# Routing descent on VectorE alone, with q and k copied by ScalarE, weights normalised by GpSimd, and exponentials one window further ahead

## What was changed

- **Descent.** The scores are loaded a second time as 32 partitions x 32 for each row (`SD`). A step is now three VectorE instructions in a `Chain`: a minimum times 1/k with its row sum (64x32), a 32x32 transpose of that sum broadcast along the free axis, and a reduction of the transposed tile, which leaves the sum over 32 partitions in every one of them. TensorE has no part in it; only the last `w` and reference are spread to the 128-partition layout by one matmul with `pick`.
- **Places.** `step_at` holds lists. Descents go to `(x, 1)` of groups 7 to 20 and both halves of groups 21 to 23 (20 of them), then 6 to a window, and end in window 4. The search has its rounds of three halves each: compare, count, decide, from group 7 to group 20.
- **q and k.** All 24 groups are evacuated by ScalarE. q and k of block 1 are made from `Y`; those of block 0 from `h`, and GpSimd multiplies `r2` in afterwards, in place.
- **Windows.** GpSimd does the normalising products; VectorE keeps the reciprocals. Buffers `pr` and `sm` are three deep; scores run three windows ahead and exponentials two. In windows 0 to 4 the copy of the even transposes is ScalarE's as well.

```diff
-        step_at = dict(zip(places, steps))
+        halves = [("group", x, y) for x in range(7, NG) for y in two]
+        rounds = [("window", x, y) for x in range(NW) for y in range(5)]
+        step_at = {place: [] for place in halves + rounds}
+        for j in range(N_DIG + 1):
+            step_at[halves[3 * j]].append(("compare", j))
+            step_at[halves[3 * j + 2]].append(("count", j))
+            step_at[halves[3 * j + 3]].append(("decide", j))
+        descents = halves[1:28:2] + halves[28:] + [x for x in rounds for _ in range(2 if x[2] == 0 else 1)]
+        for n in range(N_DESC):
+            step_at[descents[n]].append(("descend", n))
+        assert descents[N_DESC - 1] < ("window", 5, 0)
+        for place, step in zip(rounds[25::2], [("level", 0)] + [("end", n) for n in range(4)]):
+            step_at[place].append(step)
...
+                sp.dma_start(SD[:, :], g["s_dram"].rearrange("r (a c) -> (r a) c", c=DC)).then_inc(s_rload, 16)
...
+                for x, dst in enumerate((qt, kt)):
+                    for n in range(HM):
+                        pool.wait_ge(s_e, 4 * x + n + 1)
+                        pool.tensor_tensor(dst[:, n, tok[0]], dst[:, n, tok[0]], r2[0][:, :], ALU.mult).then_inc(s_q2, 1)
+                pool.wait_ge(s_q2, 2 * HM)
+                for i in range(NW):
+                    for e in two:
+                        pool.wait_ge(s_rc, 2 * i + e + 1)
+                        pool.tensor_tensor(pr[:, i % 3, e, :, :], pr[:, i % 3, e, :, :],
+                                           sm[:, i % 3, e, :].rearrange("p (m o) -> p m o", o=1).to_broadcast([P, HM, WIN]),
+                                           ALU.mult).then_inc(s_pr, 1)
                 pool.wait_ge(s_ini, 2)
...
-                    if kind == "v":
+                    if kind == "v" or b:
...
                         else:
                             w_x = wq if kind == "q" else wk
-                            ins = pe.matmul(p_x[:, :], w_x[:, k, n * P:(n + 1) * P], h[b][:, k, :], start=(k == 0), stop=(k == DK - 1))
+                            ins = pe.matmul(p_x[:, :], w_x[:, k, n * P:(n + 1) * P], Y[:, k, tok[1]] if b else h[0][:, k, :],
...
+                def route(steps):
+                    for kind, n in steps:
+                        if kind == "count":
+                            pe.wait_ge(s_dig, 5 * n + 3 if n else 1)
+                            size = 16 if n else 1
+                            pe.matmul(p_r[:, 0:size], blk[:, :], num[:, :] if n else gcnt[:, :], start=True, stop=True).then_inc(s_digp, 1)
...
+                    if x in (15, 17):
+                        scores(x // 2 - 7)
+                    if x == 22:
+                        scores(2)
+                evacuated(NG - 1)
                 for i in range(NW):
                     transposes(i, 0)
                     route(at("window", i, 0))
-                    if i + 2 < NW:
-                        scores(i + 2)
+                    if i + 3 < NW:
+                        scores(i + 3)
...
+                def evacuate(x):
                     b, kind, n = kind_of(x)
-                    if kind == "v":
-                        act.wait_ge(s_p, x + 1)
-                        act.activation(v[:, 4 * b + n, :], bank[BANKS[x]][:, :], ACT.Copy).then_inc(s_ve, 1)
+                    act.wait_ge(s_p, x + 1)
+                    dst = v[:, 4 * b + n, :] if kind == "v" else (qt if kind == "q" else kt)[:, n, tok[b]]
+                    act.activation(dst, bank[BANKS[x]][:, :], ACT.Copy, scale=float(DH) ** -0.5 if kind == "q" else 1.0).then_inc(s_e, 1)
...
-                value_copy(NG - 1)
+                    if x in (19, 20):
+                        exps(0, x - 19)
+                    if x in (22, 23):
+                        exps(1, x - 22)
+                evacuate(NG - 1)
                 for i in range(NW):
                     route(at("window", i, 0))
-                    if i + 1 < NW:
-                        exps(i + 1, 0)
+                    if i + 2 < NW:
+                        exps(i + 2, 0)
+                    if i < 5:
+                        weights_copy(i, 0)
                     for y in (1, 2):
                         route(at("window", i, y))
-                    act.wait_ge(s_tr, 2 * i + 2)
-                    act.wait_ge(s_o, max(0, i - 1))
-                    act.activation(pt[:, i % 2, 1, :], p_t[:, :], ACT.Copy).then_inc(s_te, 1)
+                    weights_copy(i, 1)
                     if i:
                         sums_copy(i - 1)
                     route(at("window", i, 3))
-                    if i + 1 < NW:
-                        exps(i + 1, 1)
+                    if i + 2 < NW:
+                        exps(i + 2, 1)
                     route(at("window", i, 4))
                 sums_copy(NW - 1)
 
...
+                def route(steps):
+                    for kind, n in steps:
+                        if kind == "descend":
+                            if n % PER_REF == 0:
+                                reference(n // PER_REF)
+                            down(dve.scalar_tensor_tensor(mn[:, :], E[:, :], w, kinv[:, :], ALU.min, ALU.mult, accum_out=tot[:, :]))
+                            down(dve.transpose(turn[:, :], tot[:, :].to_broadcast([RD, DC])))
+                            down(dve.tensor_reduce(w, turn[:, :], AX_X, ALU.add))
...
+                def reciprocals(i, e):
                     dve.wait_ge(s_ex, 2 * HM * i + (e + 1) * HM)
-                    dve.reciprocal(sm[:, i % 2, e, :], sm[:, i % 2, e, :]).then_inc(s_rc, 1)
-                    dve.wait_ge(s_rc, 2 * i + e + 1)
-                    dve.tensor_tensor(pr[:, i % 2, e, :, :], pr[:, i % 2, e, :, :],
-                                      sm[:, i % 2, e, :].rearrange("p (m o) -> p m o", o=1).to_broadcast([P, HM, WIN]),
-                                      ALU.mult).then_inc(s_pr, 1)
...
+                    if x in (17, 19):
                         for e in two:
-                            maxima(x // 2 - 7, e)
-                    if x in (21, 23):
-                        normalise(0, x // 2 - 10)
+                            maxima(x // 2 - 8, e)
+                    if x == 22:
+                        for e in two:
+                            reciprocals(0, e)
+                for e in two:
+                    maxima(2, e)
                 for i in range(NW):
                     route(at("window", i, 0))
-                    dve.wait_ge(s_tr, 2 * i + 1)
-                    dve.wait_ge(s_o, max(0, i - 1))
-                    dve.tensor_copy(pt[:, i % 2, 0, :], p_t[:, :]).then_inc(s_te, 1)
+                    if i >= 5:
+                        dve.wait_ge(s_tr, 2 * i + 1)
+                        dve.wait_ge(s_o, max(0, i - 1))
+                        dve.tensor_copy(pt[:, i % 2, 0, :], p_t[:, :]).then_inc(s_te, 1)
+                    if i + 1 < NW:
+                        reciprocals(i + 1, 0)
                     route(at("window", i, 1))
-                    if i + 2 < NW:
-                        maxima(i + 2, 0)
+                    if i + 3 < NW:
+                        maxima(i + 3, 0)
+                    if i + 1 < NW:
+                        reciprocals(i + 1, 1)
                     route(at("window", i, 2))
-                    if i + 2 < NW:
-                        maxima(i + 2, 1)
-                    if i + 1 < NW:
-                        normalise(i + 1, 0)
+                    if i + 3 < NW:
+                        maxima(i + 3, 1)
                     route(at("window", i, 3))
-                    if i + 1 < NW:
-                        normalise(i + 1, 1)
                     route(at("window", i, 4))
                     if i in (4, 6):
                         add(i // 2 - 2)
```

243 lines of the change are left out of this document (93 added, 150 removed).

## The computation

```python
light_out = light_local_attn(x, ...)            # windows of 128 tokens, 8 heads of 64, no mask
scores_q,  idx_q  = route(x, q_routing_token, 256)
scores_kv, idx_kv = route(x, kv_routing_token, 512)
# route: s = x . token; 49 further steps of a_n = log k - logsumexp(s + b), b = -relu(s + a);
#        scores = exp(s + a + b); top_k(scores)
routed_out = heavy_attn(x[idx_q], x[idx_kv], scores_kv, ...) * scores_q
return light_out + scatter(routed_out, idx_q)
```

## Baseline

| | us |
|---|---|
| median of 3 runs | 897.37 |
| lowest, highest | 896.65, 897.7 |
| the profiled execution, its own time | 896.66 |
| its span on core 7, the slowest (granted clock 0.883) | 894.9 |
| spans of the other cores | 889.4 to 894.3 |
| `light_stage` on core 7 | 270 to 430 |
| of it: block-0 and block-1 projections | 289 to 348 |
| of it: windows 0 to 7 and the outputs | 348 to 430 |

### One profiled run, no edit

How to read it: one execution, slowest core, us unless ns; L and a number is a source line. 1 busy time by engine, 2 the same in 40 slices (tenths; PEclk the granted TensorE clock), 3 DMA queues, 4 the chain that set the end, 5 groups by cost and what they waited for, 6 DMA issues and landing times. The chain is left out here.

```text
span 894.9 us, 10969 instructions; the slowest of 8 cores (889.4 to 894.9 us)
## 1 busy us (share of the span) xinstructions
PE 718.1 (80%) x3682; PEld 417.3 (47%) x3682; DVE 458.2 (51%) x1294; ACT 346.8 (39%) x790; POOL 100.8 (11%) x93
## 2 busy tenths in 40 slices
PE   4675769999896997787897773668898799889597
PEld 2354223343341354676554531323476475367474
DVE  0463868887313456564406626435784224677132
ACT  1230025556634213353123324134665332677341
POOL 0005000003000200000000000305331002442000
PEclk9895579999998999579899896969899699989799
DMA  8166980000000400000200005314000000000000
GB/s 214 70 184 132 180 212 2 2 2 1 3 0 1 142 1 0 1 1 2 48 1 0 2 0 162 102 62 138 1 1 2 0 1 0 1 1 1 1 1 30
DMA packets 29081, 38.19 MB, mean 43 GB/s; under 512 B 4648, under 2 KB 19368, under 8 KB 29024
## 3 DMA queue, kind: packets, MB, share of 16 engines
q1 hardware_dynamic: 28928, 37.38, 16.5%
q10 hardware_dynamic: 96, 0.10, 0.0%
HBM read 31.45 MB, written 5.92 MB: 42 GB/s over the span
## 5 line engine op out<-in xcount | busy, mean ns | idle before, releaser
L736 ACT ACTIVATE ca_pt<-ca_p_s 128x512 f32<-128x512 f32 (+3 forms) x192 | 79.1, 495 | 95.8 <-PE ca_p_s L640 79.0
L621 PE MATMUL ca_p<-ca_ks,ca_qs 96*128 96x512 bf16 (+3 forms) x152 | 51.9, 366 | 16.1 <-DVE ca_mp L753 6.2
L637 PE MATMUL ca_p_s<-ca_qs,ca_ks 99*128 99x512 bf16 (+3 forms) x192 | 51.6, 338 | 2.4 <-DMA ca_qs<-ca_mt 2.2
L753 DVE CUSTOM_DVE_ANT_0 ca_p<-ca_p,g_band 128x256 f32<-128x256 f32 (+3 forms) x98 | 47.2, 510 | 12.0 <-PE ca_p L621 9.3
L1688 ACT ACTIVATE g_Y<-g_X,lo_nm,lo_rn 128x256 f32<-128x256 f32 x80 | 46.9, 591 | 0.0
L649 PE MATMUL ca_p_o<-ca_pt,ca_vg 128*32 128x512 f32 (+3 forms) x384 | 41.1, 501 | 1.2 <-DVE ca_osb L779 0.7
L621 PEld LDWEIGHTS ca_p<-ca_ks,ca_qs 96*128 96x128 bf16 x152 | 14.3, 100 | 58.4 <-DVE ca_mp L753 27.2
L756 DVE TENSOR_REDUCE ca_mp<-ca_p 128x1 f32<-128x512 f32 x54 | 35.3, 682 | 9.5 <-PE ca_p L621 9.3
L2394 DVE SCALAR_TENSOR_TENSOR ml_hh<-ml_p_a,g_ml_vec,ml_ge 128x320 f32<-128x320 f32 x24 | 13.2, 551 | 50.2 <-ACT ml_ge L2360 50.2
L1576 PE MATMUL lo_p_s<-lo_kt,lo_qt 64*128 64x256 f32 x160 | 25.8, 446 | 13.1 <-DVE lo_nm L1817 8.7
L2360 ACT ACTIVATE ml_ge<-ml_p_g,g_ml_vec 128x320 f32<-128x320 f32 x24 | 12.7, 527 | 52.4 <-PE ml_p_g L2324 52.4
(11 more groups left out here) (369 smaller groups left out, 1585.6 us busy)
## 6 DMA issues: line engine op xcount, KB each, us to landing
part_dram<-sp_part SPq DMA_DIRECT2D x12, 256.0 KB, 2.7
g_ml_w<-in_mlp_w_dram SPq DMA_DIRECT2D x2, 1536.0 KB, 15.6
ca_qs<-part_dram SPq DMA_DIRECT2D x18, 128.0 KB, 9.8
ca_ks<-part_dram SPq DMA_DIRECT2D x18, 128.0 KB, 10.7
v_dram<-sp_v SPq DMA_DIRECT2D x2, 1024.0 KB, 5.3
g_wmod<-in_wmod_dram SPq DMA_DIRECT2D x1, 1536.0 KB, 13.9
ca_vg<-v_dram SPq DMA_DIRECT2D x3, 512.0 KB, 14.7
g_ml_w<-in_mlp_w_dram SPq DMA_DIRECT2D x2, 768.0 KB, 16.3
```

What stands on the lines that cost most here:

```text
L621: pe.matmul(bank[:, 0:c1 - c0], qs[r][0:R0, j, t * P:(t + 1) * P], ks[r][0:R0, j, c0:c1], start=True, stop=True).then_inc(s_s1, 1)
L637: ins = pe.matmul(p_s[j][:, c0:512], ks[u][0:R0 + 3, j, kt * P:(kt + 1) * P], qs[u][0:R0 + 3, j, n * 512 + c0:(n + 1) * 512], start=True, ...
L736: act.activation(pt[:, st % 2, j, c0:512], p_s[j][:, c0:512], ACT.Exp).then_inc(s_ex, 1)
L753: dve.tensor_tensor_reduce(bank[:, 0:c1 - c0], bank[:, 0:c1 - c0], band[:, 512 - (c1 - c0):512], 1.0, -3.0e38, ALU.add, ALU.max, mp[:, t, ...
```

## Forecast, written ahead of the run

TensorE was taken to set the pace in the projections, and a ring of engines waiting for each other in windows 0 to 3. The terms sum to -18.5 us from 896.66: 878.2, so 879 for the median; range 868 to 891.

## On the chip

Run time went down by 1.5%.

The changed kernel takes 881.65 us (median of 4 runs, 880.64 to 892.25) against 897.38: a ratio of 0.985, 95% interval [0.981, 0.989]. The forecast was 879, with 868 to 891 as its range.

The account below looks back on a forecast made before the run.

Parts of the forecast that it names:

- The step of the descent: Each descent step as three chained VectorE instructions: 0.73 us, 49 steps 35.8 us.
- Projections: Before window 0: TensorE alone would reach it at 342.4, port waits delay it to 347.5; -0.8 us.
- the port: VectorE's two-operand instructions wait for GpSimd's products: 5 us late in the projections, 0.4 us per product in the windows.
- Windows 0 to 4: Windows 0 to 4, 50.7 us before: weights ready a window early, no TensorE instruction waits for the descent; -13.7 us.
- the low clock until window 3 and a second limit of 37 us: Windows 0 to 4: TensorE stays near 1.2 GHz until window 3; ScalarE and TensorE need 37 us, as VectorE does.
- ring: Windows 0 to 3 before the change: each engine waits for the next with its whole program, period 11 us.
- Window 5: Window 5, 10.0 us before: exponentials, reciprocal and product leave, level step and table loads stay; -2 us.
- Window 6: Window 6, 5.3 us before: no exponentials left, TensorE sets its length; -0.5 us.
- Window 7 and outputs: Window 7 and outputs, 15.4 us before: second transposes no longer wait behind VectorE's last product; -1.5 us.
- the shared port: Rival, chance 0.20: each GpSimd product holds VectorE's chain for its whole length, 20.6 us in place of 9; 890 us.
- The transpose is not dear: Denies a rival, chance 0.07: the descent's 32x32 transpose costs 0.69 us in place of 0.25; 900 us.
- the clock stays up: Rival, chance 0.20: TensorE keeps 2.4 GHz, VectorE alone limits the windows at 6.9 us each; 871 us.

Follow-up runs that it names:

- experiment 1: Changed kernel with GpSimd's eight products on q and k of block 0 left out; stage 124.7 us against 127.4.
- experiments 2: Changed kernel with the normalising products back on VectorE behind each reciprocal; stage 136.9 us against 127.4.
- 4: Changed kernel with each descent step's 32x32 transpose made twice in a row; stage 139.4 us against 127.4.
- 10: Kernel of experiment 9 with five descent steps moved into window 5, level step to window 6, end steps in windows 6 and 7; stage 118.8 us, ratio 0.973.
- experiment 5: Changed kernel whose minimum has one SBUF operand, without factor `kinv` and the hand-on of each step's sum; stage 125.1 us against 127.4.
- Experiment 3: Changed kernel with scores, maxima and exponentials one window less far ahead, as before the change; stage 130.4 us against 127.4.
- Experiment 7: Changed kernel with all even copies on ScalarE, level and end steps later, windows 5 and 6 reciprocals ahead of them; stage 123.6 us, 0.978 of the kernel before.
- experiment 9: Changed kernel with Experiment 7's edits, four descent steps ahead of group 7, window 7's second reciprocal behind an end step; stage 119.5 us, ratio 0.973.
- 11: Kernel of experiment 10 with q of block 0 evacuated by VectorE as before the change; 872.07 us, 0.971 of the kernel before.
- Two repairs: Changed kernel with Experiment 7's edits, or with four descent steps ahead of group 7; stages 123.6 and 128.6 us against 127.4.

## Looking back

### Why the forecast held, and where its steps missed

**The step of the descent**: 0.73 us forecast, 0.73 measured, in its parts too: minimum 0.28, transpose 0.24 (0.25 forecast) and reduction 0.21, each from its start to the next. The transpose itself was 0.20 long, near the low end of its bounds, 0.17 to 0.69. The Trainium skill's 311 ns ("VectorE: DVE Perf Modes", The three transpose paths) is for a larger bf16 tile and would have been too dear here.

**Projections** -0.8, measured -0.8. The chain behind it was right in kind (minimums and compares stretched by GpSimd's products, TensorE late at the counts, ScalarE standing 3.01 us at step 13). VectorE's excess was 3.8 us, not 5, and experiment 1 gives back 2 to 3 of it. So the match is in part luck: the forecast had window 0 at 342.4, 56.1 us after the raw scores of 286.3, plus 5.1 for the port; measured it is 59.1 us without those products and 2.2 to 2.9 for them. The port was dear in the forecast by what the rest was cheap.

**Windows 0 to 4** -13.7, measured -15.2. VectorE is the limit, as experiments 2 and 4 show by adding to it, though only by some 3 us: with 9 steps fewer (10) the windows still take 31.6. The term that was mis-sized is the port, 10 x 0.4 = 4 us: at most 1.1 (experiment 5). Without it the forecast's list for VectorE was 33 us, and the windows took 33.8 on the cores with the highest clock. The other half of the step was wrong: the low clock until window 3 and a second limit of 37 us. The clock was 0.75 to 0.90, and on the cores at 0.75 the windows took 34.8 us, at 0.90 33.8, so it mattered by about 1 us. Experiment 3 shows a weaker ring than "each engine waits for the next with its whole program" once the descent's matmuls are gone: 2.3 us.

**Window 5** -2, measured -0.3. The step failed. It counted the exponentials, reciprocal and product that leave the window as its length, but the path there is the level step with its two table loads of 1.28 us, and behind it the even copy, which in windows 5 to 7 is still VectorE's. Experiment 7 moved it and the window took 5.9.

**Window 6** -0.5, measured +1.5. "TensorE's" was wrong: TensorE stands 2.50 us for an end step, made longer by GpSimd's products of the last window. With the reciprocal moved behind the end step the window took 6.0 (experiment 9), and with the end steps in windows 6 and 7 4.9 (10).

**Window 7 and outputs** -1.5, measured -0.9.

The sum is thus -15.7 against -18.5: 1.5 us better in windows 0 to 4, 3.7 worse in windows 5 and 6, 0.6 worse behind them. That the time came within the range rests on windows 0 to 4, whose mechanism held, and on misses that partly cancel. Of the rivals, the shared port is a real mechanism at about a fifth of its price (3.8 us on VectorE in the projections, about 1 at most in the windows, of 20.6). The Trainium skill's rule ("SBUF — State Buffer", SBUF: two separate sides) agrees with the rows at 311 us (compare 1.44 us, 0.42 alone); what decides is which engine comes first, and in the windows VectorE's short minimum does. The transpose is not dear. That the clock stays up came half true, and is worth about 1 us in the windows.

What stays open: why cores of one execution differ in clock in windows 5 and 6. The runs show only that the difference stands behind TensorE's pauses of 3.3 us (window 5) and 2.5 us (window 6): with the first removed, window 6 still took 7.0 or 8.6 us (experiment 7), and with both removed it is gone (9, 10 and 11). Open too is what moving the descent is worth without the products and copies that moved with it.

### What to carry to other kernels

An in-order queue that holds a step of a chain stops for it: before, TensorE stood up to 2.75 us for one descent step. Giving the whole chain to one engine can pay together with moving other work off that engine, even if it gets no lighter; these runs show the two together, and not the chain alone. Then move work off that engine, or into its idle places, until the next limit shows. Read every later piece of the program again for copies and reciprocals left on the engine behind its slowest step: here windows 5 and 6 came out 3.7 us worse than forecast. Where two engines hold each other up, look at which of them starts first: here the short minimum did, and hardly waited.

### What the runs showed that was not expected

- A pause of TensorE can cost more than its length: behind a pause of 3.3 us the same eight matmuls took 3.48 us in place of 1.99, on some cores and not on others, so that windows 5 and 6 together took from 16.2 to 20.8 us with the same waits. Without the pauses of 3.3 and 2.5 us the granted clock there was 1.00 on all eight cores.
- Projections and windows fell mostly into two groups of cores, 60.6 and 33.8 us at clocks of 0.98 and 0.90, or 62.0 and 34.8 at 0.95 and 0.76, within one execution.
- A `STREAM_TRANSPOSE` of 64 partitions by 32 f32 with a broadcast source took 0.20 us, near a reduction of the same width.
- Two repairs that looked weak alone (a gain of 3.8 us, and a loss of 1.2) gave 7.9 us together, with one reciprocal moved beside them.
